# Constant products on TensorE at three more places among the first head's stages, and these stages in a new order

### Which function is being tuned?

```python
qkvz = (hidden_states @ W_qkvz).reshape(B, S, NK, 2 * DK + 2 * R * DV)
ba = (hidden_states @ W_ba).reshape(B, S, NK, 2 * R)
...
conv = sum((xp[:, j:j + S, :] * conv_weight[:, j] for j in range(KCONV)))
mixed = jax.nn.silu(conv)
beta = jax.nn.sigmoid(b)
g = -jnp.exp(A_log) * jax.nn.softplus(a + dt_bias)
...
g = jnp.cumsum(g, axis=-1)
decay = jnp.tril(jnp.exp(jnp.tril(dg)))
M = -jnp.tril(jnp.einsum('bhnik,bhnjk->bhnij', k_beta, k) * decay, k=-1)
T = solve_triangular(eye - M, jnp.broadcast_to(eye, M.shape), lower=True)
```

### What does the change do?

WARM becomes four counts, and the stage `warm` stands at four places of START: once at the start as before, and three times more with 6, 5 and 5 products, into the bank ps[1]. The three wait until VectorE has read the first gate sums from that bank. The other stages of START keep their contents and stand in a new order; the steady order and TAIL are untouched. On TensorE the second `warm` stands behind the transposes of the first decay rows, the third between the second gate sums and the Gram products of head 0, the fourth between the second half of the Z product of head 0 and the Q product of head 1. The key weighting `kw` of head 0 on GpSimd stands ahead of the first `column`. On VectorE the V taps of head 0 all stand ahead of the second gate sums, and the last weight split of head 1 (`split_high`, 1, 2) stands behind the third `p` of head 0. Cut to the first 18 or 19 lines of START:

```diff
-WARM = 12
+WARM = (12, 6, 5, 5)
...
 START = (
-    ("load_wout", 0, 0), ("warm",), ("x_split",), ("g_exp", 0), ("g_exp", 1), ("tap", 0, K), ("g_ba",), ("tap", 0, Q),
-    ("silu", 0, K), ("mask_row", 0, 0), ("tap", 0, V0), ("g_soft", 0), ("conv", 0, K, 1), ("conv", 0, K, 2), ("silu", 0, Q),
-    ("project", 0, K), ("project", 0, Q), ("g_sums", 0), ("mask_row", 0, 1), ("tap", 0, V1), ("conv", 0, K, 3),
-    ("conv", 0, Q, 1), ("rnorm", 0, K), ("g_first", 0), ("project", 0, V0), ("conv", 0, Q, 2), ("split_low", 1, 0),
-    ("squares", 0, K), ("squares", 0, Q), ("split_low", 1, 1), ("conv", 0, Q, 3), ("g_first", 1), ("turn", 0, K),
-    ("project", 0, V1), ("key_tokens", 0, 0), ("turn", 0, Q), ("diagonal", 0, 0), ("conv", 0, V0, 1), ("conv", 0, V0, 2),
-    ("conv", 0, V0, 3), ("conv", 0, V1, 1), ("g_soft", 1), ("spread", 0, 0), ("project_z", 0, 0), ("conv", 0, V1, 2),
-    ("g_sums", 1), ("decay", 0, 0), ("split_high", 1, 0), ("z", 0, 0), ("conv", 0, V1, 3), ("keys", 0, 0), ("split_high", 1, 1),
-    ("split_high", 1, 2), ("diagonal", 0, 1), ("g_factors",), ("g_rows",), ("column", 1, 0), ("gram", 0, 0), ("column", 1, 1),
-    ("system", 0, 0), ("silu", 0, V0), ("rounded", 0, 0), ("rounded", 0, 1), ("silu", 0, V1), ("system", 0, 1),
-    ("mask_row", 1, 0), ("tap", 1, K), ("gram", 0, 1), ("column", 2, 0), ("attn", 0, 0), ("mask_row", 1, 1), ("presets",),
-    ("u_first", 0, 0), ("u_first", 0, 1), ("load_rows", 1, 0), ("z", 0, 1), ("column", 2, 1), ("t_first", 0, 0),
-    ("t_first", 0, 1), ("t_copy", 0, 0), ("project", 1, K), ("project_z", 0, 1), ("project", 1, Q), ("split_low", 1, 2),
-    ("u_copy", 0, 0), ("p_mm", 0, 0), ("attn", 0, 1), ("t_mm", 0, 0), ("tap", 1, Q), ("u_mm", 0, 0), ("p_mm", 0, 1),
-    ("vt", 0, 0), ("low", 0, 0), ("turn", 0, V0), ("t_mm", 0, 1), ("u_mm", 0, 1), ("mask_row", 2, 0), ("t_copy", 0, 1),
-    ("u_copy", 0, 1), ("p", 0, 0), ("conv", 1, K, 1), ("silu", 1, K), ("conv", 1, K, 2), ("p", 0, 1), ("p_mm", 0, 2),
-    ("conv", 1, K, 3), ("conv", 1, Q, 1), ("turn", 0, V1), ("p", 0, 2), ("vt", 0, 1), ("t_copy", 0, 2), ("mask_row", 2, 1),
-    ("t_mm", 0, 2), ("conv", 1, Q, 2), ("u_copy", 0, 2), ("p", 0, 3), ("squares", 1, K), ("kw", 0, 0), ("split_high", 0, 0),
...
+    ("x_split",), ("warm", 0), ("g_ba",), ("g_soft", 0), ("load_raw", 0, 0), ("project", 0, K), ("conv", 0, K, 1),
+    ("project", 0, Q), ("mask_row", 0, 0), ("g_exp", 0), ("mask_row", 0, 1), ("g_exp", 1), ("rnorm", 0, K), ("split_low", 1, 0),
+    ("tap", 0, K), ("g_sums", 0), ("conv", 0, K, 2), ("conv", 0, K, 3), ("tap", 0, Q), ("conv", 0, Q, 1), ("split_low", 1, 1),
+    ("silu", 0, K), ("tap", 0, V0), ("conv", 0, Q, 2), ("tap", 0, V1), ("conv", 0, Q, 3), ("squares", 0, K), ("load_rows", 1, 0),
+    ("g_first", 0), ("diagonal", 0, 0), ("g_first", 1), ("load_rows", 0, 0), ("key_tokens", 0, 0), ("silu", 0, Q),
+    ("conv", 0, V0, 1), ("warm", 1), ("conv", 0, V0, 2), ("squares", 0, Q), ("diagonal", 0, 1), ("load_raw", 1, 0),
+    ("conv", 0, V0, 3), ("project", 0, V0), ("turn", 0, K), ("conv", 0, V1, 1), ("decay", 0, 0), ("g_soft", 1),
+    ("project", 0, V1), ("load_wout", 0, 0), ("split_high", 1, 0), ("keys", 0, 0), ("turn", 0, Q), ("spread", 0, 0),
+    ("project_z", 0, 0), ("conv", 0, V1, 2), ("column", 1, 0), ("kw", 0, 0), ("conv", 0, V1, 3), ("column", 1, 1),
+    ("split_low", 0, 0), ("g_sums", 1), ("split_high", 1, 1), ("split_low", 0, 2), ("warm", 2), ("z", 0, 0), ("system", 0, 0),
+    ("g_rows",), ("split_high", 0, 2), ("g_factors",), ("system", 0, 1), ("rounded", 0, 0), ("gram", 0, 0), ("gram", 0, 1),
+    ("rounded", 0, 1), ("rnorm", 0, Q), ("project", 1, K), ("attn", 0, 0), ("presets",), ("z", 0, 1), ("u_first", 0, 0),
+    ("tap", 1, K), ("u_first", 0, 1), ("silu", 0, V0), ("t_first", 0, 0), ("mask_row", 1, 0), ("silu", 0, V1), ("t_first", 0, 1),
+    ("project_z", 0, 1), ("warm", 3), ("attn", 0, 1), ("project", 1, Q), ("p_mm", 0, 0), ("t_copy", 0, 0), ("p", 0, 0),
+    ("u_copy", 0, 0), ("t_mm", 0, 0), ("conv", 1, K, 1), ("tap", 1, Q), ("conv", 1, K, 2), ("vt", 0, 0), ("mask_row", 1, 1),
+    ("t_copy", 0, 1), ("p", 0, 1), ("silu", 1, K), ("turn", 0, V0), ("conv", 1, K, 3), ("column", 2, 0), ("u_mm", 0, 0),
+    ("p", 0, 2), ("p_mm", 0, 1), ("split_high", 1, 2), ("low", 0, 0), ("u_copy", 0, 1), ("vt", 0, 1), ("t_mm", 0, 1),
+    ("conv", 1, Q, 1), ("t_copy", 0, 2), ("u_mm", 0, 1), ("conv", 1, Q, 2), ("split_low", 1, 2), ("p_mm", 0, 2), ("turn", 0, V1),
+    ("u_copy", 0, 2), ("p", 0, 3), ("rnorm", 1, K), ("conv", 1, Q, 3), ("turn", 1, K), ("mask_row", 2, 0), ("key_tokens", 1, 0),
...
-        ba_bank, cum_bank, row_bank, first_rows_bank, warm_bank = ps[0], (ps[1], ps[2]), ps[0], (ps[3], ps[4]), ps[7]
+        ba_bank, cum_bank, row_bank, first_rows_bank, warm_bank = ps[0], (ps[1], ps[2]), ps[0], (ps[3], ps[4]), (ps[7], ps[1], ps[1], ps[1])
...
         def _(pe):
             PASSES = [(k, pw, px) for k in range(KT) for pw, px in ((0, 0), (0, 1), (1, 0))]
-            def warm():
-
-                pe.wait_ge(made.sem, 1)
-                for _ in range(WARM):
-                    nc.tensor.matmul(warm_bank[:, 0:128], ones[:, :], ones[:, :], start=True, stop=True)
+            def warm(i):
+
+                if i == 0:
+                    pe.wait_ge(made.sem, 1)
+                else:
+                    pe.wait_ge(late_ready.sem, 1)
+                for _ in range(WARM[i]):
+                    nc.tensor.matmul(warm_bank[i][:, 0:128], ones[:, :], ones[:, :], start=True, stop=True)
             def gate_products():
```

More of the change, by code:

```diff
@@ L151 @@
-    ("vt", 0, 0), ("low", 0, 0), ("turn", 0, V0), ("t_mm", 0, 1), ("u_mm", 0, 1), ("mask_row", 2, 0), ("t_copy", 0, 1),
-    ("u_copy", 0, 1), ("p", 0, 0), ("conv", 1, K, 1), ("silu", 1, K), ("conv", 1, K, 2), ("p", 0, 1), ("p_mm", 0, 2),
-    ("conv", 1, K, 3), ("conv", 1, Q, 1), ("turn", 0, V1), ("p", 0, 2), ("vt", 0, 1), ("t_copy", 0, 2), ("mask_row", 2, 1),
-    ("t_mm", 0, 2), ("conv", 1, Q, 2), ("u_copy", 0, 2), ("p", 0, 3), ("squares", 1, K), ("kw", 0, 0), ("split_high", 0, 0),
-    ("residual", 0, 0), ("t_copy", 0, 3), ("load_raw", 0, 0), ("split_high", 2, 0), ("conv", 1, Q, 3), ("tap", 1, V0),
@@ L156 @@
[L156 to L189, removed]
@@ L190 @@
-    ("attn", 2, 0), ("system", 2, 1), ("load_raw", 4, 0), ("fix", 1, 0), ("x_copy", 0, 1), ("turn", 2, Q), ("tap", 3, Q),
-    ("load_rows", 0, 0), ("out_mm", 0, 0), ("column", 0, 0), ("gram", 2, 0), ("fix", 1, 1), ("residual", 1, 0), ("t_copy", 2, 0),
-    ("column", 0, 1), ("column", 5, 0), ("resid_mm", 1, 1),
+    ("x_split",), ("warm", 0), ("g_ba",), ("g_soft", 0), ("load_raw", 0, 0), ("project", 0, K), ("conv", 0, K, 1),
+    ("project", 0, Q), ("mask_row", 0, 0), ("g_exp", 0), ("mask_row", 0, 1), ("g_exp", 1), ("rnorm", 0, K), ("split_low", 1, 0),
@@ new lines @@
+    ("p", 0, 2), ("p_mm", 0, 1), ("split_high", 1, 2), ("low", 0, 0), ("u_copy", 0, 1), ("vt", 0, 1), ("t_mm", 0, 1),
+    ("conv", 1, Q, 1), ("t_copy", 0, 2), ("u_mm", 0, 1), ("conv", 1, Q, 2), ("split_low", 1, 2), ("p_mm", 0, 2), ("turn", 0, V1),
+    ("u_copy", 0, 2), ("p", 0, 3), ("rnorm", 1, K), ("conv", 1, Q, 3), ("turn", 1, K), ("mask_row", 2, 0), ("key_tokens", 1, 0),
+    ("t_mm", 0, 2), ("u_mm", 0, 2), ("p_mm", 0, 3), ("p", 0, 4), ("split_high", 2, 0), ("project", 1, V0), ("squares", 1, K),
@@ new lines @@
+    ("t_mm", 0, 3), ("t_copy", 0, 3), ("u_mm", 0, 3), ("silu", 1, Q), ("p_mm", 0, 4), ("column", 2, 1), ("load_rows", 2, 0),
+    ("tap", 1, V0), ("u_copy", 0, 3), ("conv", 1, V0, 1), ("tap", 1, V1), ("conv", 1, V0, 2), ("conv", 1, V1, 1),
+    ("t_copy", 0, 4), ("p", 0, 5), ("conv", 1, V0, 3), ("u_copy", 0, 4), ("project", 1, V1), ("t_mm", 0, 4), ("conv", 1, V1, 2),
+    ("keys", 1, 0), ("u_mm", 0, 4), ("column", 3, 0), ("load_raw", 2, 0), ("conv", 1, V1, 3), ("t_copy", 0, 5), ("resid", 0, 0),
@@ new lines @@
+    ("u_copy", 0, 5), ("decay", 1, 0), ("low", 0, 1), ("resid", 0, 1), ("mask_row", 2, 1), ("squares", 1, Q), ("p_mm", 0, 5),
+    ("rounded", 1, 0), ("residual", 0, 0), ("system", 1, 0), ("split_low", 2, 0), ("z", 1, 0), ("rounded", 1, 1),
+    ("split_high", 2, 1), ("column", 3, 1), ("t_mm", 0, 5), ("z", 1, 1), ("silu", 1, V0), ("u_mm", 0, 5), ("system", 1, 1),
+    ("y_copy", 0, 0), ("attn", 1, 0), ("spread", 1, 0), ("fix", 0, 0), ("tap", 2, K), ("silu", 1, V1), ("turn", 1, Q),
+    ("resid_mm", 0, 0), ("load_rows", 3, 0), ("t_copy", 1, 0), ("fix", 0, 1), ("tap", 2, Q), ("u_first", 1, 0),
@@ new lines @@
+    ("resid_mm", 0, 1), ("u_copy", 1, 0), ("diagonal", 1, 0), ("vt", 1, 0), ("t_first", 1, 0), ("diagonal", 1, 1),
+    ("gram", 1, 0), ("y_copy", 0, 1), ("fix_mm", 0, 0), ("u_first", 1, 1), ("gram", 1, 1), ("t_first", 1, 1),
+    ("split_high", 2, 2), ("attn", 1, 1), ("q_part", 0, 1), ("fix_mm", 0, 1), ("t_copy", 1, 1), ("project_z", 1, 0),
+    ("project_z", 1, 1), ("y", 0, 0), ("p", 1, 0), ("project", 2, K), ("conv", 2, K, 1), ("p_mm", 1, 0), ("u_copy", 1, 1),
```

(22 more changed lines are left out.)

### Where does the old version spend its time?

The page is one execution under the profiler, slowest core; times in us unless marked ns, Lnnn a source line. Parts: engine busy times, 40 slices in busy tenths (PEclk is TensorE's granted clock), DMA queues, the critical chain, the costliest instruction groups (busy, mean ns, idle before and its releaser), DMA issues.

```text
span 574.2 us, 15744 instructions; the slowest of 8 cores (571.1 to 574.2 us)
## 1 busy us (share of the span) xinstructions
PE 537.7 (94%) x5687; PEld 474.4 (83%) x5687; DVE 503.1 (88%) x1027; ACT 438.9 (76%) x1227; POOL 377.0 (66%) x448
## 2 busy tenths in 40 slices
PE   8777899999999999999999999999999999998996
PEld 6455788988898888889888989888889889887795
DVE  1978989898899999799999889999989898986675
ACT  2765889777879986968988787898687797866463
POOL 1129778586767769485867667785848482637574
PEclk7869999999999999999999999999999999999999
DMA  7116041511020223022112202020100000000001
GB/s 192 51 70 194 2 103 65 130 53 60 1 93 21 93 73 114 20 60 53 57 38 94 92 21 93 20 93 20 57 20 2 21 2 2 19 2 20 2 2 37
DMA packets 11323, 31.02 MB, mean 54 GB/s; under 512 B 1392, under 2 KB 4464, under 8 KB 11248
## 3 DMA queue, kind: packets, MB, share of 16 engines
q1 hardware_dynamic: 11104, 29.96, 17.3%
q10 hardware_dynamic: 144, 0.07, 0.0%
HBM read 29.43 MB, written 0.59 MB: 52 GB/s over the span
## 4 chain that ended last, share of the span: by engine, by line
PE 78%; ACT 9%; DVE 7%; issue 4%; DMA 1%; POOLq 0%; POOL 0%; SPq 0%; DVEq 0%; ACTq 0%
PE ps L677 14%; PE ps L858 7%; PE ps L699 7%; PE ps L832 5%; PE ps L806 5%; PE ps L737 4%; PE ps L716 4%; PE ps L748 4%; PE ps L819 4%; PE ps L791 4%; PE ps L759 4%; PE ps L765 3%; PE ps L797 3%; PE ps L889 2%; PE ps L775 2%
## 5 line engine op out<-in xcount | busy, mean ns | idle before, releaser
L1172 DVE SCALAR_TENSOR_TENSOR conv<-ps,par,conv 128x510 f32<-128x510 f32 (+2 forms) x192 | 140.8, 740 | 1.2 <-ACT conv L958 0.7
L677 PE MATMUL ps<-xb,wb 128*128 128x512 f32 x360 | 98.4, 408 | 1.1 <-ACT zs L972 0.7
L1220 DVE CAST_PREDICATED pl<-maskpar,ps 128x512 f16<-128x512 uint16 x96 | 67.3, 701 | 11.0 <-PE ps L748 10.3
L1012 ACT ACTIVATE t<-ps 128x512 f16<-128x512 f32 x96 | 58.0, 604 | 24.3 <-PE ps L759 22.8
L677 PEld LDWEIGHTS ps<-xb,wb 128*128 128x128 f32 x360 | 63.5, 189 | 13.0 <-ACT zs L972 1.1
L1451 POOL TENSOR_TENSOR xo<-xo,zs 128x512 f32<-128x512 f32 (+1 forms) x34 | 41.9, 1231 | 33.9 <-DVE xo L1274 32.1
L1386 POOL TENSOR_TENSOR wb<-wraw,wb 128x512 fp32r<-128x512 f32 x45 | 57.6, 1290 | 8.5 <-DVE wb L1160 8.5
L958 ACT ACTIVATE conv<-ps,par 128x512 f32<-128x512 f32 x64 | 44.4, 694 | 22.1 <-PE ps L677 16.4
L1016 ACT ACTIVATE u<-ps 128x512 f16<-128x512 f32 x96 | 57.7, 601 | 3.6 <-PE ps L765 2.3
L1391 POOL TENSOR_TENSOR wo<-wo_raw,wo 128x512 fp32r<-128x512 f32 x16 | 20.4, 1277 | 51.2 <-DVE wo L1165 51.2
L858 PE MATMUL ps<-wo,xt 128*128 128x256 f32 x384 | 53.5, 287 | 0.0
(11 more groups left out here) (166 smaller groups left out, 1552.2 us busy)
## 6 DMA issues: line engine op xcount, KB each, us to landing
wraw<-in_Wqkvz SPq DMA_DIRECT2D x15, 768.0 KB, 4.9
decays<-rows_scratch SPq DMA_DIRECT2D x15, 512.0 KB, 4.1
wo_raw<-in_W_out SPq DMA_DIRECT2D x16, 256.0 KB, 2.7
ff_raw<-in_WdownT SPq DMA_DIRECT2D x1, 1024.0 KB, 11.0
ff_raw<-in_WupT SPq DMA_DIRECT2D x1, 1024.0 KB, 6.2
ff_raw<-in_WgateT SPq DMA_DIRECT2D x1, 1024.0 KB, 6.2
wraw<-in_Wqkvz SPq DMA_DIRECT2D x3, 256.0 KB, 6.4
xo<-in_xT SPq DMA_DIRECT2D x1, 512.0 KB, 6.3
```

The lines of the kernel that those rows point to most:

```text
L677: last = nc.tensor.matmul(proj_bank[c][:, :], wb[a % 2][:, pw, k, c * D:(c + 1) * D], xb[:, px, k * S:(k + 1) * S], start=(i == 0), stop=( ...
L1012: nc.scalar.activation(halves(t16_, l, 0), packed(t_bank, l), ACT.Copy).then_inc(t_ready.sem, 1)
L1172: nc.vector.scalar_tensor_tensor(out=conv[c][:, back:S], in0=proj_bank[c][:, 0:S - back], scalar=tap(c, back, a), in1=conv[c][:, back:S], ...
L1220: nc.vector.copy_predicated(halves(pl[l], l, 0), mask[:, None, :, :].broadcast_to([128, NU, C // (4 << l), 2 << l]), packed(p_bank, l)).th ...
```

### What were the times without the change?

| | |
|---|---|
| median of 3 runs | 577.09 us (576.11 to 577.16) |
| profiled execution, its own time | 575.96 us |
| its span on the slowest core | 574.2 us (571.1 to 574.2 over the cores) |
| mean granted TensorE clock, all cores | 0.98 to 0.99 |
| TensorE matmuls, busy | 537.7 us (94%) |
| VectorE, busy | 503.1 us (88%) |
| ScalarE, busy | 438.9 us (76%) |
| GpSimd, busy | 377.0 us (66%) |

### What happened to the run time?

Faster: a run takes 0.57% less time than it did.

The changed kernel takes 574.05 us (median of 7 runs, 573.59 to 576.32), the kernel before 578.24 us beside it (7 runs, 576.11 to 578.84). The ratio of the means is 0.9943, with a 95% interval from 0.9921 to 0.9964: 0.6% faster, about 3.3 us; the medians lie 4.2 us apart. On another occasion, with five runs of the changed kernel, the ratio was 0.9937 (0.9924 to 0.9951).

What follows compares the result with a forecast made beforehand. The first 60 us or so were taken to decide, limited by PE's lowered clock at the Grams and POOL without a gap from 43.05 to 63 us; 1.2 + 1.6 = 2.8 us off 577.1 gave 574.3 us, range 571.0 to 577.8.

Steps and rivals of the forecast that it cites:

- the Grams' term: Head 0's eight Gram matmuls on PE, 3.79 us: full clock would save 1.7 us, half of that 0.8; counted 1.2 us.
- the other 1.6 us: Net for key products moved, weight split shed and V taps during gate sums, against DVE's wait before its second tap.
- The Grams' clock: PE, 24 to 42 us: constant products before the Grams bring full clock, about 2.1 us in place of 3.79.
- The hedge: For the Grams' clock, 1.2 us counted, between 1.7 us saved at full clock and 0.8 us for half of that.
- The cost of the products: Sixteen constant products on PE, estimated at 0.13 to 0.27 us each, falling mostly into idle time.
- V taps during the gate sums: DVE works on two V taps, 0.74 us each, while PE sums the gates; part of 1.6 us net.
- The counterweight: DVE now waits for the first gate sums before its second tap, which costs about one tap.
- The key products on GpSimd: POOL's 2.09 us key products at 52.71 move right after the diagonals, into its 2.24 us wait for the row DMA.
- The weight split on VectorE: DVE sheds the 1.18 us weight split from the inversion chain; part of 1.6 us net.
- The inversion's stretch as a gain of its own: POOL has no gap from 43.05 to 63 us; relief there is counted within the 1.6 us net.
- the other side: Products queue without raising the clock, 1.3 us each time, and regrouped stages after 60 us leave PE waiting: 579 us; slower 0.13.

### Why the forecast of 574.3 us came out, and where it was wrong

The kernel went from 578.24 to 574.05 us, ratio 0.9943 (0.9921 to 0.9964). The forecast was 2.8 us off 577.1; about 3.3 us were measured. The direction and the main mechanism held; the steps that did not are told below. That the time came within 0.3 us of the forecast is in part luck: the base was 1.1 us too low and the gain too small, the Grams' term was 0.7 us short of what the Grams gained, and the other 1.6 us were added up from four terms of which one, the V taps, came as told. "Grams" are head 0's Gram products, "the inversion" is its triangular inversion, and times over cores are means over the eight cores of one execution. Core span is a core's time from its first to its last instruction.

**The main cause.** Five constant products in TensorE's wait between the second gate sums and head 0's Gram products see to it that the Grams run at full clock in place of half, in the new order. The Grams go from 3.78 to 1.90 us on every one of the eight cores. With these five alone, and the other eleven left out, the kernel took 574.74 us, ratio 0.9939. With the new order and no added products the ratio was 0.9976 and the Grams took 2.92 to 3.63 us. So some 2 us of the gain come with the five products, and 1.4 us with the order alone. The five mostly hold a clock that is already up: on six of the eight cores they took 1.28 or 1.29 us, the time at full clock, from their first on; in a second execution of the same kernel on four. In the old order, where they ran at half on five cores, the clock came back by the Grams or early in them on four of these. Without them the clock fell in the 2 us of wait or in the Grams, or it had not come up.

**The Grams' clock: right, and undersized.** The forecast counted 1.2 us, a mean between all and half of the gain. It came in full: 1.88 us in the Grams themselves and 2.3 us from the Grams' start to the inversion's first product (10.06 to 7.77 us), 0.2 us of which come from one core of the execution before, where VectorE's float16 mask products had fallen under GpSimd's column additions. The hedge was argued from no row. It had some ground all the same: in the old order the same products left one core of eight at half clock.

**The cost of the products: at the upper end, harmless to the time.** They were estimated at 0.13 to 0.27 us each. Each product shows as two records of the timeline, which the estimate overlooked; five take 1.29 us at full clock, 0.26 us each, at the upper end. The first six took 2.49 us on the slowest core, partly at half clock, and 2.28 us of them stand on its chain of waits, not in idle time. Yet leaving eleven of the sixteen out did not change the time: ratio 0.9939 against 0.9937. The mean core span was even 0.85 us longer without them.

**V taps during the gate sums: right.** From the second softplus to the Grams it takes 10.17 us in place of 10.76, 0.6 us saved. Before, VectorE idled for 0.64 us between one tap and the end of the gate sums, and did the other tap behind them; after, both taps fill that time. The counterweight that the forecast set against it, one tap of 0.74 us lost to the wait for the first gate sums, is not seen: the time from the first gate operation to the second softplus averages 13.64 us after and 13.66 us before.

**The key products on GpSimd: wrong.** The forecast, and the account of the change ahead of it, put them ahead of the first `column`, into the wait for the row DMA. In the new list `column` of head 1 stands first, and the trace shows the key products behind it, at 45.14 us, while the 4.24 us of waiting stay empty. They do move out of the later stretch, from 52.71 us, so part of what the later stages bring may still be theirs; no run separates them.

**The weight split on VectorE: wrong.** The forecast had 1.18 us of it leave the inversion's chain. The row that it read was the first split of head 2, not the last of head 1 that the change moves; the chain of waits after the change still holds it, with 1.21 us. Nor is 1.18 us what a split costs. VectorE's timeline before, on core 2, shows two splits:

```profile
33.74 0.42 DVE L1160 CAST wb<-wraw 128x512 fp32r<-128x512 f32 x1
...
53.82 1.26 DVE L1160 CAST wb<-wraw 128x512 fp32r<-128x512 f32 x1
```

The long one runs beside GpSimd's key products (52.71 to 54.80 us). On three cores where it starts behind them it takes 0.42 us. After the change it runs beside two column additions and takes 1.30 us. So most of the time of this row is GpSimd's work beside it, which moving a split on VectorE alone does not remove.

**The inversion's stretch as a gain of its own: not in the time; it showed only with the rest.** The new order of the stages behind the inversion's start, put behind the old order ahead of it and without added products, measured 1.0009 (0.9995 to 1.0022). Left out of the whole change it cost some 1.6 us of mean core span, ratio 0.9968 against 0.9937. Where the clock stays full from 42 to 66 us, the new order takes 45.6 us on four cores of one execution from the inversion to head 0's first output product, and the old one behind the same fast Grams 46.4 to 46.8 us on three. Behind the slow Grams it is 44.9 and 45.0 us on two cores, where the kernel before has 45.9 to 46.9 us on seven. The forecast missed what eats it: the clock falls again in that stretch on one to six cores of every profiled execution. In the execution of 576.32 us the slowest core has 0.76 from 48 to 54 us and 0.72 from 60 to 66 us, and takes 47.85 us; a core with full clock takes 45.6 us. Engines by stretch of that core (5) in the same execution:

```profile
48.00:54.00 6.00, 3.96 (x57) 2.74 (x55) 4.95 (x8) 4.50 (x13) 5.19 (x7) 1.00 0.46 131
54.00:60.00 6.00, 5.24 (x58) 4.43 (x59) 5.94 (x12) 4.46 (x12) 3.31 (x4) 1.00 0.28 87
60.00:66.00 6.00, 6.00 (x49) 5.34 (x49) 5.93 (x11) 5.52 (x9) 5.54 (x8) 1.00 0.02 4
```

It spans 567.9 us, against 574.5 us. Of the 6.6 us between the two, 4.4 us are there by the inversion's first product (39.53 and 43.91 us). They begin with the gates: VectorE's first gate operation starts at 8.39 us on one and at 11.54 us on the other, where the 32 KB DMA of the gate parameters was 9.1 us on its way in place of 5.6 us.

**What the other side would have been.** The forecast's way to a slower kernel was products that queue without raising the clock, and later stages that fall out of step. The same products in the old order came near it: ratio 0.9999 (0.9982 to 1.0016), with the Grams at 2.0 to 2.2 us on seven cores. In its one profiled execution VectorE's float16 mask products fell under GpSimd's column additions on two cores, 2.44 us in place of 0.75, and on a third the clock stayed at half for the Grams, and that core spanned 577.7 us. The time is that of the slowest core, so a gain on five of eight cores was worth nothing there. The kernel before has the same collision on one core of eight, so the short Grams did not bring it about; whether they make it more frequent is open. The five profiled executions in the new order up to the inversion show no such collision on any core: in the changed kernel it is 7.76 to 7.78 us from the Grams to the inversion on each of the eight.

**What stays open.** Why the columns start later, measured from the Grams, in the new order with fast Grams (6.3 us or more, against 5.6 to 6.1 us on four cores of the old order with the products) was not isolated; the order of the gate rows' copy, the V taps and the DMA issue all changed at once. Nor was it tried whether the waits ahead of the falls of the clock between 42 and 66 us can be filled in the same way. How the 1.4 us of the order alone divide among the V taps, the key products and the later stages is open too.

### What carries over to other kernels?

A few constant products in a wait of TensorE pay where three things hold: the granted clock falls in that wait or has fallen, the products fit into the wait, and the next matmuls behind it are on the chain. Look at what the clock does just ahead of the wait, since the products can hold it more surely than raise it; here five of sixteen gave all of the gain in time. Then read every core, not only the slowest: a change that helps most cores and lets one slip measures as nothing. And before a long operation on the chain is counted as saved, look for the same one elsewhere in the trace: one that takes three times as long as its like may be held up by another engine beside it.

### What did the runs show of the hardware that was not expected?

- VectorE's float16 products of two SBUF tensors go from 0.75 us to 2.44 us for two when GpSimd runs two 512-column float32 additions at the same time; six float16 copies went from 2.10 to 5.08 us on one core, and a cast of 512 columns went from 0.42 to 1.26 us. It can go the other way too: on three cores of the kernel before VectorE kept its 0.75 us and the two additions took 2.65 to 2.68 us in place of 2.04. A VectorE operation that reads PSUM and one SBUF tensor took 0.65 us beside GpSimd's columns (kernel before, core 2, 44.98 us), no more than elsewhere.
- The clock of the same program differs from core to core and run to run between 18 and 66 us. In the kernel before it was full on seven of eight cores from 42 us on; in the changed kernel it fell again between 45 and 66 us on four of eight cores in one execution and on five in another, though all cores run the same matmuls in the same order.
- One 32 KB DMA at the start landed 5.6 us after its issue on one core and 9.1 us on another of the same execution, and the 3.15 us between the two cores' first gate operations (8.39 and 11.54 us) were still there at the Grams, where they had become 4.4 us.
